# Routing of both token halves in two parts of eight tiles, spread over attention and expert steps; shared experts in the first expert stage

### What does this kernel compute?

```python
x = x + tanh(g_xattn[0]) * L0_xattn(layernorm(x), ctx)   # 16 heads, l2-normed q and k, no softmax, then a gelu MLP 128-512-128
x = x + tanh(g_ffn[0]) * L0_ffn(layernorm(x))
#   scores = sigmoid(x @ gate_w.T); 64 experts in 8 groups; the best 4 groups, in them the best 8 experts a token
#   rw = 2.5 * scores of the chosen / their sum
#   out = sum_e rw[:, e] * mlp_e(x)  (each 128-88-128, silu)  +  shared mlp (128-176-128, silu)
x = x + tanh(g_xattn[1]) * L1_xattn(layernorm(x), ctx)   # sigmoid attention
x = x + tanh(g_ffn[1]) * L1_ffn(layernorm(x))            # 16 experts, all computed, 4 weighted a token
```

### What was edited?

The routing of each half goes in two parts of eight tiles. Of the first half's, the later part of `choose` and everything behind it runs in 14 portions, one after each VectorE attention step of the second half; the second half's later part runs in the first expert stage, with 22 and 23 as the steps of its ranks and total. The scatter waits for each part's rows and counts its completions by part. The shared experts of all eight groups run in the first expert stage, four steps a group, their weights packed as 128 + 48 columns and not 88 + 88. In attention `residual` is one instruction and not two (the mean's part is added in `y`), and `vn` reads the normalised context that `z` wrote. The VectorE loop over attention steps is unrolled, and the expert loads wait for the last MLP matmul and not for the last addition behind it.

```diff
-        SHARED = 20
-        RANKS_AT, TOTAL_AT = 10, 11
+        RANKS_A, TOTAL_A, COUNTS_A = 1, 2, 3
+        ROWS_AT, LOGITS_AT, CHOOSE_AT = (8, 9), 10, 12
+        RANKS_AT, TOTAL_AT = 22, 23
+        SHARED_AT = [*range(4, 8), *range(12, 20), *range(24, 44)]
+        T_RANKS, T_TOTAL = 8, 9
...
-                pool.wait_ge(t_rw, c + 1)
+                pool.wait_ge(t_rw, 2 * c + 1)
...
-                    if c and t == 2 * G:
-                        pool.wait_ge(t_rw, CHUNKS + 1)
-                    if t == 1 + 2 * G * c:
+                    if t == 2 * G:
+                        pool.wait_ge(t_rw, 2 * c + 2)
+                    if t == 1 + 2 * G:
                         pool.wait_ge(t_te, c + 1)
                         pool.dma_start(te_d[c].rearrange("(p k) -> p k", k=2),
                                        TE[0:SLOTS // 2, c, :]).then_inc(t_ted, 16)
-                    if t == 3 + 2 * G * c:
+                    if t == 3 + 2 * G:
                         pool.wait_ge(t_ted, 16 * (c + 1))
                         pool.dma_start(TER[0:1, c * SLOTS:(c + 1) * SLOTS], te_d[c:c + 1, :]).then_inc(t_ter, 16)
                     for k in range(TOPK):
@@ -958,7 +966,7 @@
                         pool.indirect_dma_start(
                             out=xs[c], in_=XR[:, t, :], in_offset=None,
                             out_offset=bass.IndirectOffsetOnAxis(ap=POS[:, b * TOPK + k:b * TOPK + k + 1], axis=0),
-                        ).then_inc(p_sc[t % 2], 16)
+                        ).then_inc(p_sc[t // (2 * G)], 16)
...
                 def residual(b):
                     i = b - lo
-                    S.step(v.tensor_scalar(Y[:, b, :], X[:, b, :], meanx[:, one(i)], rstdx[:, one(i)],
-                                           ALU.subtract, ALU.mult))
-                    S.done(v.tensor_tensor(Y[:, b, :], Y[:, b, :], ROWS[:, R_BO:R_BO + D], ALU.add))
+                    S.done(v.scalar_tensor_tensor(Y[:, b, :], X[:, b, :], rstdx[:, one(i)], ROWS[:, R_BO:R_BO + D],
+                                                  ALU.mult, ALU.add))
 
                 def vn(b):
-                    i = b - lo
-                    S.step(v.tensor_scalar(VN, CTX[:, b, :], meanc[:, one(i)], rstdc[:, one(i)],
-                                           ALU.subtract, ALU.mult))
-                    S.step(v.tensor_tensor(VN, VN, ROWS[k, R_LN1G:R_LN1G + D], ALU.mult))
-                    v.tensor_tensor(VN, VN, ROWS[k, R_LN1B:R_LN1B + D], ALU.add).then_inc(a_vn, 1)
+                    dve.wait_ge(a_z, b + 1)
+                    S.step(v.tensor_tensor(VN[c], ZC[b // TC][b % 2], ROWS[k, R_LN1G:R_LN1G + D], ALU.mult))
+                    v.tensor_tensor(VN[c], VN[c], ROWS[k, R_LN1B:R_LN1B + D], ALU.add).then_inc(a_vn, 1)
...
-                if c:
-                    slot_counts(c - 1)
-                    positions(c - 1)
-                    eight_positions()
-                    rows_of_positions(c - 1)
-                    slot_table(c - 1)
                 queries(lo)
                 keys(lo)
+
+                def routing(n):
+                    if n == 0:
+                        counts_a(c - 1)
+                    elif n == 1:
+                        positions_of(0)
+                    elif n == 2:
+                        rows_of_positions(c - 1, 0, 2 * G)
+                        choose(c - 1, 1, (0,))
+                    elif n == 3:
+                        choose(c - 1, 1, (1, 2))
+                    elif n == 4:
+                        choose(c - 1, 1, (3, 4))
+                    elif n == 5:
+                        choose(c - 1, 1, (5,))
+                    elif n == 6:
+                        choose(c - 1, 1, (6,))
+                    elif n == 7:
+                        choose(c - 1, 1, (7, 8))
+                    elif n == 8:
+                        chosen_scores(c - 1, 0)
+                    elif n == 9:
+                        counts_b(c - 1, 0)
+                        counts_b(c - 1, 1)
+                    elif n == 10:
+                        positions_of(1, 0)
+                        positions_of(1, 1)
+                    elif n == 11:
+                        positions_of(1, 2)
+                        rows_of_positions(c - 1, 2 * G, TC)
+                    elif n == 12:
+                        table_of_both(c - 1, 0)
+                        table_of_both(c - 1, 1)
+                    elif n == 13:
+                        chosen_scores(c - 1, 1)
...
-                dve.wait_ge(m_z, hi)
-                tile_stats(slice(2 * G, TC))
-                routed_z(c, 2)
-                routed_z(c, 3)
-                choose(c, 0, range(5, 7))
-                choose(c, 0, range(7, 9))
                 if c == 0:
-                    shared_h(0)
-                    shared_h(1)
+                    dve.wait_ge(m_z, hi)
+                    tile_stats(slice(2 * G, TC))
+                    routed_z(c, 2)
+                    routed_z(c, 3)
                     attention(c + 1, True)
-                    shared_x(0)
-                    choose(c, 1, range(0, 2))
-                    shared_x(1)
-                    choose(c, 1, range(2, 5))
-                    shared_h(2)
-                    shared_h(3)
-                    choose(c, 1, range(5, 7))
-                    shared_x(2)
-                    choose(c, 1, range(7, 9))
-                    shared_x(3)
...
-                    counts_a()
-                    positions_of(0)
-                    rows_of_positions(last, 0, 2 * G)
-
-                def second_choice(k):
-                    if 0 <= k < 9:
-                        choose(last, 1, (k,))
+                    choose(last, 0, (5,))
+
+                def routing(k):
+                    if k == -1:
+                        choose(last, 0, (6,))
+                    elif k == 0:
+                        choose(last, 0, (7, 8))
+                    elif k == 1:
+                        dve.wait_ge(m_z, B // G)
+                        tile_stats(slice(2 * G, TC), part=0)
+                    elif k == 2:
+                        tile_stats(slice(2 * G, TC), part=1)
+                    elif k == COUNTS_A:
+                        counts_a(last)
+                    elif k == COUNTS_A + 1:
+                        positions_of(0)
+                    elif k == COUNTS_A + 2:
+                        rows_of_positions(last, 0, 2 * G)
+                    elif k == COUNTS_A + 3:
+                        dve.wait_ge(p_sc[1], 16 * TOPK * (TC // 2) * last)
+                        routed_z(last, 2)
+                    elif k == COUNTS_A + 4:
+                        routed_z(last, 3)
+                    elif 0 <= k - CHOOSE_AT < 9:
+                        choose(last, 1, (k - CHOOSE_AT,))
...
                 def shared(g, j):
                     if j == 0:
                         pe.wait_ge(r_x, g)
-                        if g == GC:
+                        if g == 0:
+                            pe.wait_ge(t_rout, NRK + 2)
+                        if g == 1:
+                            pe.wait_ge(t_s, 2 * CHUNKS)
+                        if g == 3:
                             pe.wait_ge(t_rout, NRK + 4)
-                    elif j < 4:
-                        pe.wait_ge(r_si if j % 2 else r_h, 2 * g + (j + 1) // 2)
+                    elif j == 1:
+                        pe.wait_ge(r_si, 2 * g + 1)
+                    elif j == 2:
+                        pe.wait_ge(r_h, 2 * g + 1)
                     else:
+                        pe.wait_ge(r_si, 2 * g + 2)
                         pe.wait_ge(r_h, 2 * g + 2)
-                    if j < 4:
-                        mm(bank(7, 1, 0, EI), SGW[:, j, :], XT4[g], start=True, stop=True)
+                    if j < 2:
+                        mm(bank(7), shared_w[j], XT4[g], start=True, stop=True).then_inc(r_gu, 1)
+                    elif j == 2:
+                        mm(bank(7, 1, 0, S_END - S_GU), shared_w[2], XT4[g], start=True, stop=True).then_inc(r_gu, 1)
                     else:
                         for t in range(G):
-                            for n in range(2):
-                                mm(PS[:, 7, t * D:(t + 1) * D], SHH[n][:, t * P:(t + 1) * P], SDW[:, n, :],
-                                   start=(n == 0), stop=(n == 1))
+                            for n, m in enumerate((P, S_LO)):
+                                ins = mm(PS[:, 7, t * D:(t + 1) * D], SHH[n][0:m, t * P:(t + 1) * P], SDW[0:m, n, :],
+                                         start=(n == 0), stop=(n == 1))
+                        ins.then_inc(r_o, 1)
```

More of the change, by code:

```diff
@@ L164, in build @@
         XT4 = [Yf[:, 512 * g:512 * (g + 1)] for g in range(B // G)]
[L165 to L168, removed]
+        SIL = A1[:, 2560:3072]
+        SHH = [ZT[:, :], A1[0:S_LO, 6656:7168]]
         RS, RC, RA, RB, RK = (RT5[:, 1024 * i:1024 * (i + 1)] for i in range(5))
@@ L270, in build @@
```

(156 more changed lines are left out.)

175 lines of the change are left out of this document (55 added, 120 removed).

### What does the profiler show before the change?

One profiled execution on the slowest core, in us unless ns is written; L12 is line 12 of the kernel. 1 busy time (PEld: TensorE's weight loads), 2 busy tenths in 40 slices (PEclk: granted clock), 3 DMA queues, 4 the chain that ended last, 5 costly groups with the idle time before them and its releaser, 6 DMA issues.

```text
span 1158.4 us, 21632 instructions
## 1 busy us (share of the span) xinstructions
PE 1050.1 (91%) x6903; PEld 803.0 (69%) x6903; DVE 860.1 (74%) x2866; ACT 619.2 (53%) x1080; POOL 509.6 (44%) x520
## 2 busy tenths in 40 slices
PE   4999998967799998969999969998989998999998
PEld 2556665644456666659988969997976666766776
DVE  4988887687888886678765435878785988979743
ACT  2556654434456664535544434554537666756775
POOL 0000000000577777006777777777736777771000
PEclk9999999988899999979999988999989999989999
DMA  9999300000011112415666656775654555454231
GB/s 268 317 283 304 136 1 1 1 1 1 31 49 54 53 53 64 92 55 186 221 196 207 223 195 193 222 219 180 211 172 169 194 185 168 146 209 172 120 134 71
DMA packets 106148, 166.70 MB, mean 144 GB/s; under 512 B 13663, under 2 KB 64855, under 8 KB 101401
## 3 DMA queue, kind: packets, MB, share of 16 engines
q1 hardware_dynamic: 89534, 131.79, 34.8%
q0 software_dynamic: 16512, 33.59, 9.5%
HBM read 95.86 MB, written 69.47 MB: 143 GB/s over the span
## 4 chain that ended last, share of the span: by engine, by line
PE 67%; DVE 22%; issue 4%; ACT 3%; DMA 2%; POOL 0%; SPq 0%; DVEq 0%; ACTq 0%
PE PS L1987 8%; PE PS L727 6%; PE PS L2006 6%; PE PS L715 6%; PE PS L1831 5%; PE PS L1821 4%; PE PS L1798 4%; PE PS L1814 4%; PE PS L1793 4%; PE PS L1979 3%; PE PS L1996 3%; PE PS L1806 2%; PE PS L1891 2%; DVE sb_A L552 2%; PE PS L1884 2%
## 5 line engine op out<-in xcount | busy, mean ns | idle before, releaser
L958 POOL DMA_INDIRECT sorted_rows<-sb_XR,sb_POS x256 | 248.6, 971 | 437.3 <-PE PS L1806 298.0
L977 POOL DMA_INDIRECT sb_Y<-sorted_out,sb_POS x256 | 258.5, 1010 | 101.7 <-issue 65.2
L727 PEld LDWEIGHTS PS<-sb_RT,sb_A 128*128 128x128 f32 x1024 | 132.5, 192 | 76.3 <-issue 45.8
L727 PE MATMUL PS<-sb_RT,sb_A 128*128 128x128 f32 x1024 | 137.8, 278 | 8.1 <-DVE sb_A L552 7.9
L1987 PE MATMUL PS<-sb_WGU,sb_A 128*128 x768 | 133.5, 317 | 0.0
L1690 DVE TENSOR_TENSOR sb_A<-PS,sb_A 128x512 f32<-128x512 f32 x96 | 66.3, 691 | 75.2 <-PE PS L2006 72.6
L552 DVE SCALAR_TENSOR_TENSOR sb_A<-sb_A,sb_RW 128x512 f32<-128x512 f32 x124 | 85.1, 689 | 46.2 <-ACT sb_A L403 44.3
L2006 PE MATMUL PS<-sb_RW,sb_A 88*128 x768 | 105.4, 281 | 13.9 <-DVE sb_A L1690 13.8
L1987 PEld LDWEIGHTS PS<-sb_WGU,sb_A 128*128 128x128 f32 x768 | 117.9, 193 | 0.0
L715 PE MATMUL PS<-sb_WGU,sb_RT 128*128 128x512 f32 x224 | 116.2, 600 | 0.0
L403 ACT ACTIVATE sb_A<-sb_A 128x512 f32<-128x512 f32 x128 | 91.6, 716 | 41.3 <-DVE sb_A L552 41.3
(11 more groups left out here) (327 smaller groups left out, 1913.5 us busy)
## 6 DMA issues: line engine op xcount, KB each, us to landing
sb_RW<-routing SPq DMA_DIRECT2D x31, 1024.0 KB, 5.1
sorted_rows<-sb_RT SPq DMA_DIRECT2D x2, 12288.0 KB, 77.6
sb_A<-sorted_rows SPq DMA_DIRECT2D x96, 256.0 KB
sorted_out<-sb_A SPq DMA_DIRECT2D x96, 256.0 KB
sb_WGU<-in_wgu SPq DMA_DIRECT2D x1, 5664.0 KB, 61.9
sorted_rows<-sb_XR,sb_POS POOLq DMA_INDIRECT x256
sb_Y<-sorted_out,sb_POS POOLq DMA_INDIRECT x256
sb_RW<-in_wd SPq DMA_DIRECT2D x1, 2816.0 KB
```

Of the source, the lines that this page charges most:

```text
L727: ins = mm(PS[:, 4 + g % 2, t * D:(t + 1) * D], SX[k % 4][:, t * P:(t + 1) * P], W2E[:, e, :], start=False, stop=(e == E1 - 1 and t == G - 1))
L958: pool.indirect_dma_start(out=xs[c], in_=XR[:, t, :], in_offset=None, out_offset=bass.IndirectOffsetOnAxis(ap=POS[:, b * TOPK + k:b * TOPK ...
L977: pool.indirect_dma_start(out=GBUF[r][:, k * D:(k + 1) * D], out_offset=None, in_=ys[c], in_offset=bass.IndirectOffsetOnAxis(ap=POS[:, b * ...
```

### How fast was the old version?

| what | value |
|---|---|
| time, median of 3 runs (lowest to highest) | 1161.27 us (1157.53 to 1162.96) |
| the profiled execution's own time | 1160.4 us |
| its span | 1158.4 us, mean granted TensorE clock 0.962 |
| TensorE busy | 1050.1 us (91%) |
| VectorE busy | 860.1 us (74%) |
| ScalarE busy | 619.2 us (53%) |
| GpSimd busy | 509.6 us (44%) |
| chain that ended last, by engine | TensorE 67%, VectorE 22%, issue 4%, ScalarE 3%, DMA 2% |

### What happened to the run time?

The kernel needs nearly the same time, 0.46% more.

The changed kernel takes 1166.11 us (median of 20 runs, 1162.09 to 1172.45), the kernel before 1161.47 us in runs beside it. The ratio is 1.0046, with a 95% interval of 1.0033 to 1.0058: slower by about 5 us, and 20 us above the 1146 us of the prediction. The profiled execution has a span of 1163.2 us (before: 1158.4) and a mean granted clock of 0.963 (0.962).

A forecast was written before the change was run, and what follows sets the result against it. TensorE was taken to bound the kernel inside attention and expert steps, VectorE's routing between stages. Terms -35 - 13 + 6 + 32 gave -10 us, taken as -15 for possibly overstated delays: 1146 us, range 1126 to 1166.

The forecast's parts named there:

- Border one: First MLP's last matmuls to second attention's first transpose, 57 us: 22 us estimated to stay, 35 us gained.
- Attention: Second half's attention: routing portions of about 2.2 us each in VectorE's slack, ranks on TensorE; 6 us given back.
- Border two: Second MLP's end (501.1) to first expert matmuls (524.53), 23 us: loads wait for less, about 13 us gained.
- border three: First to second expert stage: rows at step 29, then 64 DMAs; second stage begins some 32 us later after the first's start.
- the 32: Second expert stage's start, counted from the first's: some 32 us later than before, holding the 23 us of added work.
- The term behind it: First expert stage: a shared group priced at 3 x 0.86 + 1.79 = 4.4 us, its down product at 1.79.
- the forecast 23: First expert stage: 14 us of shared groups and some 9 us of rows, logits, ranks and VectorE work added.
- its 115 us: First expert stage: the second part's rows come at step 29, about 115 us into the stage.
- The sum: Whole kernel: -35 - 13 + 6 + 32 = -10 us, taken as -15 since delays may be overstated.
- a way to the slower side: Attention portions overflow by 14 us, first scatter ends 5 us late, first-to-second expert stage takes 38: together 1168 us.

### Why was the prediction wrong?

The main cause of the measured outcome: what the change won ahead of the expert stages came back, and more, in the first of them. Won were 33.3 us between the first MLP and the second attention, 6.5 between the second MLP and the expert stage and 4.6 before both, less 6.0 in between: 38 us. From the first expert stage's first transpose, its first work on TensorE, to the second stage's it is 223.6 us now and was 179.4, 44 us more. Two things make it so. First, TensorE has more to do there: its last matmul of the stage ends 211.8 us after the first transpose and not 171.0, since the shared experts that had run behind the first MLP run here now, and since the new split of their weights made each group's down product (the last of its four steps, back to 128 columns) 3.14 us long and not 1.79. Second, the second stage can't begin before the second half's rows are all scattered. The scatter of their second part waits for step 29 of the 48 of the first stage, where VectorE delivers their rows, and four shared groups (of the eight that now run there), routing and waits for VectorE stand ahead of step 29; this holds the second stage some 5 us longer than the matmuls would.

Runs bear out both. With the down product taken over 128 and 128 rows, nothing else changed, the kernel took 1158.0 us (0.9977 of before). With one shared group moved behind step 29, and all work kept, it took 1159.6 us (0.9992, not told apart from the kernel before); with both edits 1154.6 us (0.9945). With the four groups behind step 29 left out altogether it stayed at 1164.5 us, though the stage's matmuls ended 25 us sooner: there the scatter alone held it.

- **Border one (first MLP to second attention).** Forecast were 35 us gained of 57. Measured were 33.3. Right: the later half of the choice, the counts, the positions and the shared experts left VectorE's and TensorE's path there. But 24 of the 33 us are matmuls of TensorE (busy 35.5 us there before, 11.3 after), much of which the first expert stage then had to do (busy 204.7 us up to its last matmul, not 167.8).
- **Attention.** Forecast were 6 us lost to portions of routing on VectorE and the computing of ranks on TensorE. Measured were 6.0 from the second attention's first transpose to the end of the MLP, net of what the shorter normalising gives. That the number fits is in part luck: only 4.0 of them lie in the attention steps (169.6 us, not 165.5), of which 1 is a longer stretch at half clock at their start (granted clock 0.70 and not 0.81 in the first 9.4 us). The other 2.0 are in the MLP, whose first product took 5.40 us and not 3.70, with the granted clock at 0.96 over the MLP and not 1.00. Not forecast were 4.6 us gained ahead of border one; the lighter VectorE steps of the first attention are the likely source, but no run had them alone.
- **Border two (second MLP to first expert stage).** Forecast were 13 us gained of 23. Measured were 6.5 of 15.3. The 23 came from a misread row: the piece at 524.53 us, taken for the first expert matmuls, was a later step's, in a listing of the longest pieces only. The first was at 519.16 us. The scatter was the limit here too: its last DMA was issued at 472.7 us, behind the MLP's end at 469.3, and the first transpose came at 478.0.
- **The first expert stage and border three (first to second expert stage).** This is the step that failed. The second stage's start was put 32 us later after the first's than before; measured were 44.1. The mechanism was named rightly, more work in the stage and, behind it, rows at step 29 and 64 scatters, but its terms were too small. The work was put at 23 us more; up to the last matmul it was 40.8. Step 29 was put at 115 us into the stage and came at 129.4; the scatters behind it were put at 80 us and took 85.3, as 64 of 1.26 us with two small table transfers between them. Part of this was hidden by two slips the other way: 115 and 80 leave 8 us to the second stage's start that the forecast doesn't name, and 6.1 were measured; and its old stage, counted from the misread 524.53 us, was 5.4 us too short, which made the forecast's difference larger. 14.4 + 5.3 - 2.2 - 5.4 = 12.1 us, the error of the 32.
- **The term behind it: the down product.** A shared group's down product was priced at 1.79 us, as the kernel before had it, and took 3.14, since it now mixes 128 and 48 rows: 5.4 us for the four groups ahead of step 29, 10.8 for all eight. With the mix mended alone step 29's rows came 7.5 us sooner (121.9 us into the stage), the last matmul 15.8 us sooner, which is 25.0 us later than before and close to the forecast 23, and the second stage began 35.9 us later than before and not 44.1. So 8.2 of the 12.1 us are the mix, with what it did to the clock.
- **What stays open.** Of the 14.4 us by which step 29 was late the mix explains 7.5. The other 7 were not isolated, and the forecast doesn't say what its 115 us are made of. With 128 rows TensorE still was idle for 4.3 of the 121.9 us. The chain of waits of the changed kernel shows one wait for VectorE (pieces under 0.2 us left out), and TensorE's timeline its size:

```profile
501.68 0.61 DVE sb_RT L1594
502.31 0.70 DVE sb_RT L1598
503.18 0.98 DVE sb_RT L1600 x7
504.18 0.70 DVE sb_ZT L1718
504.92 1.11 PE PS L2003 x2
```

```profile
504.92 1.11 PE L2003 MATMUL PS<-sb_Y,sb_SGW 128*112 128x512 f32 x2 [1.11 <-DVE sb_ZT L1718]
```

The shared multiply of 0.70 us stands on VectorE behind 2.3 us of positions, and TensorE, which has expert matmuls to do until 503.8 us, is idle for 1.1 us until it is done.

- **The sum.** The terms gave -10 us, and 5 more were then taken off because the delays might be overstated. They were understated. With the measured terms, -4.6 - 33.3 + 6.0 - 6.5 + 44.1 - 1.0 = +4.7 us, against 4.8 between the spans. From -15 to that are 19.7 us: 12.1 in the first expert stage, 6.5 in border two, 5 taken off, 1.7 in border one, less 4.6 and 1.0 gained elsewhere. The prediction named a way to the slower side, 1168 us, with border three at 38 us: the right place, though 14 us in attention were no part of what came, and its terms (14 and 5 more, and 38 for 32) add up to 1176 us from the sum of -10 and not to 1168. It also took TensorE to stand still for 11 of 20 us ahead of the second stage; the idle piece there was 8.5.

### What carries over to other kernels?

When work moves off one serial path into a stage, list every event that the next stage waits for, and price the move at each: work put ahead of the step that releases the slowest chain costs in full, work behind it next to nothing (here 5 us a group against half a microsecond), until the work itself becomes the last event, as it did here when one group had been moved. Time won early is kept only if all those events move forward with it, and time that an engine spent on work that merely moves is not won. The price of a piece of work is taken anew when its shape changes. A start time is read from the timeline of the engine, not from a list of the longest pieces.

### What did the runs show of the hardware?

A matmul of 48 contraction rows between matmuls of 128 is dearer than one of 128 rows. The timeline of the changed kernel (start us, us, engine, line, operation, operands) has one product after the other every 0.42 us; with 128 rows everywhere the eight products of a group take 1.79 us, 0.22 each:

```profile
509.57 0.49 PE L2007 MATMUL PS<-sb_SDW,sb_ZT 128*128 128x128 f32 x2
509.99 0.48 PE L2007 MATMUL PS<-sb_SDW,sb_A 48*128 48x128 f32 x2
```

Each line is one product of two instructions. The Trainium skill, page "TensorEngine Tiling (Array Packing)", section "Key Properties", says that "Changing tiling mode (not just tile) drains the TensorE". That fits: 88 and 88 rows before, and 128 and 128 in the run, had no such cost (1.79 us a group each). That 48 rows select another mode here is not shown by a run.

The granted clock was the other surprise. Busy time by window of the changed kernel; behind the window and its length stand the busy times of TensorE's matmuls and weight loads, VectorE, ScalarE and GpSimd with their instructions, then the granted clock as a share of full speed, the DMA share and GB/s:

```profile
580.00:600.00 20.00, 19.83 (x120) 16.77 (x119) 11.11 (x35) 7.93 (x15) 7.22 (x8) 0.91 0.42 133
...
620.00:640.00 20.00, 19.56 (x108) 16.60 (x107) 10.31 (x27) 7.03 (x14) 13.58 (x15) 0.83 0.47 142
```

and with 128 rows:

```profile
580.00:600.00 20.00, 19.38 (x142) 17.36 (x140) 16.05 (x53) 9.36 (x18) 7.66 (x8) 1.00 0.50 162
...
620.00:640.00 20.00, 19.57 (x148) 17.74 (x147) 11.04 (x31) 8.46 (x17) 15.15 (x17) 1.00 0.57 185
```

A mean of 0.91 or 0.83 means that part of the window ran at the lower level of 1.2 GHz and not at 2.4. Cut into pieces of 5 us, the granted clock is 0.96 and 0.70 from 590 to 600 us, and 0.71 and 0.60 from 630 to 640; both times TensorE had waited for VectorE and then gone through a mixed down product. With 128 rows the waits are there too and the clock stays at 1.00. The other runs agree: from 490 to 665 us all five traces with mixed rows have one or two such stretches (a piece of 5 us below 0.9), and the two with 128 rows have none. What the stretches cost can be estimated from the granted clock: (0.04 + 0.30) x 5 = 1.7 us ahead of step 29 and (0.29 + 0.40) x 5 = 3.5 behind it. With 10.8 us for the eight down products that makes 16.0 us, against the 15.8 us by which the stage's last matmul came sooner with 128 rows. Why the clock falls behind a mixed product and not behind the others is not shown.
